# First attention of a two-layer kernel: key and value projections as three float16 products of split rows and split weights

## The chip, the cores and the metric

The kernel runs on one core of one Trainium2 chip. The metric is the device time of one execution in microseconds; the median of three runs is compared. TensorE is called PE in the rows, VectorE DVE, ScalarE ACT, GpSimd POOL and SyncE SP; PEld is TensorE's weight load. A projection here is a matrix product of the context rows with a weight matrix.

## The reference, cut to what matters

The program has four stages: attention to a context, a quantized feed-forward layer, a second attention, and a mixture of experts. Only the first stage is touched. For each of 32 batch elements it does this (56 query rows, 1500 context rows of 128 values, 16 heads of 16):

```python
y_dca = y[:, -DCA:, :]          # the last 16 context rows
y_main = y[:, :-DCA, :]         # 1484 rows
kv_dca = (y_dca @ Wkv_dca + bkv_dca).reshape(b, DCA, 2, H, HD)
k_dca = _ln(kv_dca[:, :, 0], kn_dca_w, kn_dca_b)
q = _ln((x @ Wq + bq).reshape(b, s1, H, HD), qn_w, qn_b)
kv = jnp.concatenate([y_main @ Wk + bk, y_main @ Wv + bv], axis=-1)
kv = kv.reshape(b, s2, H, 2 * HD)
k = _ln(kv[..., :HD], kn_w, kn_b)
v = kv[..., HD:]
ctx = _attn(qT, k.transpose(0, 2, 1, 3), v.transpose(0, 2, 1, 3))
ctx_dca = _attn(qT, k_dca..., v_dca...)
return (ctx + DCA_WEIGHT * ctx_dca) @ Wo + bo
```

The change touches `y_main @ Wk` and `y_main @ Wv`.

## The kernel before

One batch element (a "batch" below) is worked through in 12 slots; slot `j` computes the scores of 124 context rows on PE, ACT takes their exponential, and PE multiplies the exponentials of the slot before with the values. Between these, pieces of work for other batches are woven in by a table written by hand, `SLOTS0`: for each slot a list of pieces that stand between the scores and the values product, and a list of those behind it. PE, ACT and DVE each work through that same table in its order, each taking its own pieces; no engine passes over a piece that is not ready. Two batches, an even and an odd one, make one turn of a hardware loop; the first and the last pair of batches are written out apart, and a prologue prepares the first batch.

The pieces, where `.0`, `.1`, `.2` are the three blocks of 496 context rows (the third has the 16 special rows behind it):

- `T`: PE transposes the rows into a PSUM bank; ACT copies them to `ctx_t` in SBUF (line 950), in float32.
- `K0`, `K1`: the keys of one half of the heads, `wk` times `ctx_t`, a float32 product with 496 columns (line 844). ACT reads the bank twice, into `kc` and `ksq`.
- `V0`, `V1`: the mean square over a head by a product with `same_head`; ACT takes its logarithm into `krs`, later one exponential over the three blocks. POOL multiplies `kc` by `krs` (line 1145), DVE splits the keys into `key_hi` and `key_lo` (lines 1028, 1032), and SP's DMAs stack them.
- `W0`, `W1`: the values, for two chunks of 124 rows each, `ctx_t` times `wv`, a float32 product with 256 columns per chunk (line 855), which ACT copies out; `WD` is that of the 16 special rows.
- `M0` to `M7`: a product with 496 or 512 columns whose largest entry per row DVE finds (line 1041). Then `R` turns the negated maxima (`shift_col`) into two rows of `q_diag`, on which the scores of the next batch wait (`row_ready`).
- `SD`, `OT`, `C`, `Y`: the special rows' scores, and the end of the batch before.

T, K0 and V0 in the second half of the slots prepare the batch after next; K1, V1, W, WD, M and R prepare the next one.

PSUM has two banks for the scores, two for M, one for the values and a ring of three for the other pieces. A piece waits until the bank that it takes has been read by its reader. For M this means that the third of three in a row waits until DVE has read the first:

```python
def maxima_bank(m, b):
    return M + (3 * m + b) % 2
...
    at_least(pe, m_free, maxima_before(batch, m, b) - 1)
```

Besides its bank, `K0` waits until `T` of its block has been read (`behind`), and `V0` until `K0` has. `Ring` counts, for each reader, how many pieces it has read; `reader0` says who reads which piece ("a" for ACT, "v" for DVE, "m" for M).

The second attention has products of the changed kind already (lines 1950, 1965 to 1969): a high and a low float16 part on each side, and three products, high with high, high with low, low with high, added up in PSUM.

Of the kernel before, what the change touches and what calls it, by code (L numbers as in the profile page):

```python
# [19 lines left out]
F16 = mybir.dt.float16  # L20
# [4 lines left out]
P = 128  # L25
# [29 lines left out]

UP = 16.0
HPAIRS = HEADS // 2
PARTS = 3 * 2 * HD0
# [313 lines left out]
def layer0_memory(k, s):  # L372
    sb = lambda name, shape, dt=F32: k.sbuf(s, name, shape, dt)
    k.wk = sb("wk", [DC, D])
    k.wkv_d = sb("wkv_d", [DC, 2 * D])
    k.wv = sb("wv", [DC, D])
# [12 lines left out]
    k.bv_sum = sb("bv_sum", [P, 2])  # L389
    k.bo_b = sb("bo_b", [TT, D])  # L390
    k.q_stack = sb("q_stack", [PARTS, HPAIRS, TOK], F16)
    k.q_hi = sb("q_hi", [P, 2, TOK], F16)
    k.q_block = sb("q_block", [P, 2, 8, SEQ], F16)
    k.q_diag = [sb(f"q_diag{i}", [P, HPAIRS, 2, SEQ], F16) for i in range(2)]
    k.key_stack = [sb(f"key_stack{i}", [P, HPAIRS, 3, BANK], F16) for i in range(2)]
    k.key_hi = sb("key_hi", [P, 2, 3, BANK], F16)
    k.key_lo = sb("key_lo", [P, 2, 3, BANK], F16)
    with ExitStack() as tmp:
        k.wq = k.sbuf(tmp, "wq", [P, DK, D])
        k.wo0 = k.sbuf(tmp, "wo0", [P, DK, D])  # L400
# [12 lines left out]
    k.ctx_t = sb("ctx_t", [DC, 3, BANK])  # L413
    k.maxima = sb("maxima", [TT, HPAIRS, 4])
    k.shift_col = sb("shift_col", [TT, 2, HPAIRS], BF16)
    k.probs_d = sb("probs_d", [DCA, 2, HALF])
    k.rsum = sb("rsum", [TT, 2, HPAIRS])
    k.att_t = sb("att_t", [P, 2, 2, SEQ])


def setup(k):
# [3 lines left out]
    (ld_x, ld_small, ld_w, consts, pool_own, w_ready, pe_small, small_ready, q_full, q_cen, q_log,  # L425
     q_rstd, q_var, q_hat, q_done, vec, gates_rd, stacked, act_own, q_read) = k.sems(
        "ld_x", "ld_small", "ld_w", "consts", "pool_own", "w_ready", "pe_small", "small_ready",
        "q_full", "q_cen", "q_log", "q_rstd", "q_var", "q_hat", "q_done", "vec", "gates_rd",
        "stacked", "act_own", "q_read")
    GROUP = 4 * TT  # L430

    with nc.Block() as block:
# [76 lines left out]
        def _(v):  # L509
# [35 lines left out]
            for n in range(8):  # L545
# [12 lines left out]
                chain.settle()  # L558
                v.tensor_tensor(k.q_lo[part], k.q_all[part], k.q_hi[part], ALU.subtract).then_inc(q_read, 1)
            chain.mark(v.tensor_scalar(k.bias_w[:, 2:4], k.bias_c[:, 2:4], k.lnwb[:, 2:3], None, ALU.mult))  # L560
            chain.mark(v.tensor_scalar(k.bias_w[:, 4:6], k.bias_c[:, 4:6], k.lnwb[:, 4:5], None, ALU.mult))
# [40 lines left out]
        def _(a):  # L602
# [7 lines left out]
            for n in range(9):  # L610
                if n < 8:
                    h, buf = n // 4, n % 2
                    a.wait_ge(q_full, n + 1)
                    if n >= 2:
                        a.wait_ge(q_hat, n - 1)
                        a.wait_ge(q_var, n - 1)
                    src = k.bank(n % 2, (0, P), GROUP)
                    a.activation(k.qtmp[:, buf, :], src, ACT.Identity, bias=k.bias_c[:, h:h + 1]
                                 ).then_inc(act_own, 1)
                    a.activation(k.qsq[:, buf, :], src, ACT.Square, bias=k.bias_c[:, h:h + 1]  # L620
                                 ).then_inc(q_cen, 1)
# [85 lines left out]
def layer0_attention(k):  # L707
    nc, i = k.nc, k.i
    (full, free_a, free_v, m_full, m_free, s_full, shift_done, exp_done, pv_done, rstd, khat, hi_done, lo_done,
     q_forms, dup_rows, row_ready, o_read, rs_own, att_ready, resid_done, loaded, consts) = k.sems(  # L710
         *("a0_" + n for n in (
             "shared_full", "shared_free_a", "shared_free_v", "maxima_full", "maxima_free", "scores_full",
             "shift_done", "exp_done", "pv_done", "rstd", "khat", "hi_done", "lo_done", "q_forms", "dup_rows",
             "row_ready", "o_read", "rs_own", "att_ready", "resid_done", "loaded", "consts")))
    ring = Ring(full, {"a": free_a, "v": free_v},
# [31 lines left out]
    with nc.Block() as block:  # L747
# [43 lines left out]
        def _(pe):  # L791
# [31 lines left out]
            def piece(part, pair, odd, name, b, batch):  # L823
# [16 lines left out]
                elif name[0] == "K":  # L840
                    h = int(name[1])
                    for lo, hi, dca in spans(b):
                        w = k.wkv_d if dca else k.wk
                        last = pe.matmul(k.bank(at, (0, P), hi - lo, lo), w[:, h * P:(h + 1) * P],  # L844
                                         k.ctx_t[:, b, lo:hi], start=True, stop=True)
                elif name[0] == "V":
                    last = pe.matmul(k.bank(at, (0, P), BANK), k.same_head[:, :], k.ksq[:, b, :],
                                     start=True, stop=True)
                elif name == "WD":
                    last = pe.matmul(k.bank(at, (0, DCA), D), k.ctx_t[:, 2, SPAN0:BANK],  # L850
                                     k.wkv_d[:, D:2 * D], start=True, stop=True)
# [91 lines left out]
        def _(a):  # L943
            def piece(part, pair, odd, name, b, batch):
# [3 lines left out]
                if name == "T":  # L948
                    n = spans(b)[-1][1]
                    last = a.activation(k.ctx_t[:, b, 0:n], k.bank(at, (0, P), n), ACT.Identity)  # L950
                elif name[0] == "K":
                    h = int(name[1])
                    for lo, hi, dca in spans(b):
                        c = 4 if dca else 2
                        a.activation(k.kc[:, h, b, lo:hi], k.bank(at, (0, P), hi - lo, lo), ACT.Identity,
                                     scale=k.lnwb[:, c:c + 1], bias=k.bias_w[:, c + h:c + h + 1])
                        last = a.activation(k.ksq[:, b, lo:hi], k.bank(at, (0, P), hi - lo, lo), ACT.Square,  # L957
                                            bias=k.bias_c[:, c + h:c + h + 1])
                elif name[0] == "V":
# [4 lines left out]
                elif name[0] == "W":  # L964
                    last = read_values(lambda o, s: a.activation(o, s, ACT.Identity), name, b, 1 - odd, at)
                elif name == "SD":
# [19 lines left out]
            def body(part, pair):  # L986
                for odd in range(2):
                    batch = 2 * pair + odd
                    for j in range(CHUNKS):
# [9 lines left out]
                        for side in range(2):  # L999
                            for name, b in slot0(part, odd, j, side):  # L1000
                                if reader0(name) == "a":
                                    piece(part, pair, odd, name, b, batch)
# [4 lines left out]
            for turn, (odd, pieces) in enumerate(prologue0()):  # L1007
                for name, b in pieces:
                    if reader0(name) == "a":
                        piece("pro", 0, odd, name, b, odd - 2)  # L1010
# [6 lines left out]
        def _(v):  # L1017
# [32 lines left out]
            def piece(part, pair, odd, name, b, batch):  # L1050
# [5 lines left out]
                ring.wait_full(v, part, pair, key)  # L1056
                if name == "OT":
                    prev = batch - 1
# [40 lines left out]
            v.wait_ge(consts, CONSTS)  # L1099
            for h in range(2):  # L1100
                split_keys(0, h)
            for odd, pieces in prologue0():
                for name, b in pieces:
# [1505 lines left out]
```

## Time and profile before

| | |
|---|---|
| median of three runs | 3506.65 us (3504.34 to 3513.84) |
| the profiled execution | 3506.95 us, its span 3505.2 us |
| granted clock of TensorE, mean | 0.936 |
| PE busy | 2972.1 us (85%) |
| DVE busy | 2290.1 us (65%) |
| ACT busy | 2070.6 us (59%) |
| POOL busy | 1278.7 us (36%) |

The first attention takes the stretch from about 120 to 1525 us of the span. Busy is the time in which an engine has an instruction in work. On PE the instructions are pipelined and overlap, so what one of them costs is read from the distance of its start to the start of the next. The notation `x2` of a row in order of time counts instructions run together in one row; a float32 product shows as two of them.

### The profile page before, as it was taken

Reading aid. Unit: us, or ns where it says so; the run is one execution under the profiler, and the core shown is the slowest. Engines: PE = TensorE matmul, PEld = TensorE weight load, DVE = VectorE, ACT = ScalarE, POOL = GpSimd, SP = SyncE. Lnnn points to the kernel's source line nnn. Section 1 sums busy time; section 2 is a strip of 40 time slices with the busy share of each in tenths; the row PEclk is TensorE's granted clock in tenths of the full one; section 3 lists DMA queues with packets and bytes.
Section 4 is the critical chain, followed back from the end, with each engine's and each line's share of the span. In section 5 each row is a group of like instructions: output and inputs, shape, how many; then the busy total and the mean of one; then the engine's idle time right before and its main releaser. Section 6 shows DMA issues by size and latency. Waiting matters only on the chain. (4 is left out here: it accounts for less than half of the span.)

```text
span 3505.2 us, 88112 instructions
## 1 busy us (share of the span) xinstructions
PE 2972.1 (85%) x34164; PEld 2102.7 (60%) x34164; DVE 2290.1 (65%) x3329; ACT 2070.6 (59%) x2759; POOL 1278.7 (36%) x706
## 2 busy tenths in 40 slices
PE   3699999999999999962569999999999999999666
PEld 1266666666666666642335777777777777777555
DVE  6366666666666666658966877777777777777301
ACT  2477777777777777731334766666666666666210
POOL 6132222222222222221511555555555555555211
PEclk9799999999999999985779999999999999999778
DMA  1333333333333333330023111111111111110234
GB/s 36 77 79 76 75 74 73 75 74 75 73 75 75 75 73 77 73 100 0 0 77 149 63 48 47 47 47 47 46 46 46 46 46 46 46 46 15 71 121 127
DMA packets 138033, 223.96 MB, mean 64 GB/s; under 512 B 22391, under 2 KB 98968, under 8 KB 136505
## 3 DMA queue, kind: packets, MB, share of 16 engines
q1 hardware_dynamic: 135257, 215.00, 21.5%
q0 software_dynamic: 2528, 5.12, 0.5%
q8 instruction: 221, 3.62, 0.5%
q14 instruction: 27, 0.22, 0.0%
HBM read 119.59 MB, written 22.21 MB: 40 GB/s over the span
## 5 line engine op out<-in xcount | busy, mean ns | idle before, releaser
L2230 POOL TENSOR_TENSOR probs_lo<-probs,probs_hi 125x896 f16<-125x896 f32 x384 | 734.2, 1912 | 741.1 <-ACT probs_hi L2064 741.1
L2058 ACT ACTIVATE probs<-shifted,mask_bias 125x896 f32<-125x896 f32 x384 | 400.1, 1042 | 488.7 <-DVE shifted L2105 483.8
L1041 DVE TENSOR_REDUCE maxima<-psum 112x1 f32<-112x496 f32 (+1 forms) x1024 | 510.5, 544 | 176.4 <-PE psum L820 173.3
L1145 POOL TENSOR_TENSOR kc<-kc,krs 128x1536 f32<-128x1536 f32 x64 | 220.4, 3443 | 806.4 <-ACT krs L978 806.4
L1965 PE MATMUL psum<-rows_hi,probs_hi 125*128 125x129 f16 x2688 | 479.2, 221 | 18.2 <-POOL probs_lo L2230 11.4
L2152 DVE CUSTOM_DVE_ANT_0 masked<-psum,bias_row 128x1500 bf16<-128x1500 f32 x224 | 385.4, 1720 | 142.0 <-PE psum L1922 131.6
L1969 PE MATMUL psum<-rows_hi,probs_lo 125*128 125x129 f16 x2688 | 477.9, 221 | 0.0
L1967 PE MATMUL psum<-rows_lo,probs_hi 125*128 125x128 f16 x2688 | 477.1, 220 | 0.0
L994 ACT ACTIVATE probs<-psum 124x896 f32<-124x896 f32 x384 | 354.5, 923 | 185.4 <-PE psum L806 184.8
L2105 DVE TENSOR_TENSOR shifted<-psum,shift 125x896 f32<-125x896 f32 x384 | 417.5, 1087 | 60.8 <-PE psum L1950 60.4
L2064 ACT ACTIVATE probs_hi<-shifted,mask_bias 125x896 f16<-125x896 f32 x384 | 394.4, 1027 | 0.0
L1950 PE MATMUL psum<-q_hi,ctx_hi 128*125 128x448 f16 x768 | 279.9, 364 | 44.6 <-DVE shifted L2105 33.6
L806 PEld LDWEIGHTS psum<-q_diag,key_stack 128*124 128x124 f16 (+1 forms) x3328 | 246.7, 136 | 109.8 <-issue 74.8
L820 PE MATMUL psum<-key_hi,q_block 128*112 128x496 f16 (+1 forms) x768 | 280.4, 401 | 29.3 <-DVE maxima L1041 26.0
L1965 PEld LDWEIGHTS psum<-rows_hi,probs_hi 125*128 125x128 f16 x2688 | 263.3, 98 | 67.1 <-POOL probs_lo L2230 30.6
L806 PE MATMUL psum<-q_diag,key_stack 128*124 128x112 f16 (+1 forms) x3328 | 261.7, 224 | 48.8 <-issue 43.6
L1967 PEld LDWEIGHTS psum<-rows_lo,probs_hi 125*128 125x128 f16 x2688 | 264.3, 98 | 20.1 <-issue 0.2
L1950 PE MATMUL psum<-q_lo,ctx_hi 128*125 128x448 f16 x768 | 271.1, 353 | 0.0
L1950 PE MATMUL psum<-q_hi,ctx_lo 128*125 128x448 f16 x768 | 270.9, 353 | 0.0
L1969 PEld LDWEIGHTS psum<-rows_hi,probs_lo 125*128 125x128 f16 x2688 | 263.2, 98 | 0.0
L844 PE MATMUL psum<-ctx_t,wk 128*128 128x496 f32 x384 | 213.4, 642 | 8.6 <-ACT ksq L957 8.6
L1922 PE MATMUL psum<-ctx_hi,q_hi 128*128 128x500 f16 x672 | 180.5, 376 | 30.5 <-DVE resid L2162 24.1
(370 smaller groups left out, 5403.2 us busy)
## 6 DMA issues: line engine op xcount, KB each, us to landing
key_stack<-key_hi SPq DMA_DIRECT2D x512, 96.0 KB
key_stack<-key_lo SPq DMA_DIRECT2D x256, 96.0 KB
rows<-in_ctx_dram SPq DMA_DIRECT2D x32, 750.0 KB
bias_row<-bias_scratch SPq DMA_DIRECT2D x32, 750.0 KB, 4.0
rows_raw<-in_ctx_dram SPq DMA_DIRECT2D x96, 248.0 KB
w<-in_L_ffn_w_dram SPq DMA_DIRECT2D x16, 1024.0 KB, 7.7
q_hi_scratch<-q_stage_hi SPq DMA_DIRECT2D x4, 1792.0 KB, 5.7
q_lo_scratch<-q_stage_lo SPq DMA_DIRECT2D x4, 1792.0 KB, 9.5
```

Of the source, the lines that this page charges most:

```text
L806: last = pe.matmul(dst[:, (m % 4) * TT:(m % 4 + 1) * TT], k.key_stack[odd][:, m, b, cols], k.q_diag[odd][:, m, :, :], start=True, stop=True)
L994: a.activation(k.probs[j % 2][0:CH0, :, :], scores_bank((0, CH0)), ACT.Exp, scale=SCALE0 / (UP * UP)).then_inc(exp_done, 1)
L1041: last = v.tensor_reduce(k.maxima[:, m, c:c + 1], k.bank(maxima_bank(m, b), (0, TT), hi - lo, lo), AX.X, ALU.max)
L1950: last = pe.matmul(dst, ctx, q[odd][:, h * HALF:(h + 1) * HALF], start=(n == 0), stop=(n == 2))
L1965: pe.matmul(dst[:, t // 3, at:at + DC + 1], p_hi, rows_hi, start=(j == 0 and t % 3 == 0), stop=False, skip_group_check=True)
L1967: pe.matmul(dst[:, t // 3, at:at + DC], p_hi, rows_lo, start=False, stop=False, skip_group_check=True)
L1969: last = pe.matmul(dst[:, t // 3, at:at + DC + 1], p_lo, rows_hi, start=False, stop=(j == CHUNKS - 1), skip_group_check=True)
L2058: a.activation(k.probs[j % 2][0:CH1, :, :].rearrange("p h c -> p (h c)"), src, ACT.Exp, bias=bias, scale=SCALE1 / (UP * UP)).then_inc(p_do ...
L2064: a.activation(k.probs_hi[j % 3][:, :], src, ACT.Exp, bias=bias, scale=SCALE1 / (UP * UP)).then_inc(hi_done, 1)
L2105: v.tensor_tensor(k.shifted[j % 2][:, :, :], k.banks(S, 2, (0, CH1), HALF), k.shift1[odd][0:CH1, :].rearrange("p (h c) -> p h c", h=2), AL ...
L2152: v.tensor_tensor_reduce(k.masked[:, :, :], shared(3, (0, P), SPAN1), k.bias_row[:, :, :], 1.0, -3e38, ALU.add, ALU.max, k.max_f[:, m:m + ...
L2230: g.tensor_tensor(k.probs_lo[j % 3][:, :], k.probs[j % 2][0:CH1, :, :].rearrange("p h c -> p (h c)"), k.probs_hi[j % 3][:, :], ALU.subtrac ...
```

## The change

The rows are scaled by 16 and split into a high and a low float16 part, the two weights are scaled by 256 and split likewise, and every K and W product becomes three float16 products added up in PSUM. The weights are split once, by five instructions that DVE gets in the setup. For the rows, ACT now writes the high part (`rows_t_hi`), and DVE computes the low part from the PSUM bank and the high part (`rows_t_lo`), so a T bank counts as read when DVE has done that. The 16 special rows stay in float32: DVE copies them to `ctx_d`. The scale is taken off by ACT where it reads the K and W banks. In `SLOTS0`, M4.2 moves from behind T.0 in slot 8 to the end of slot 7, and M5.2 from the end of slot 8 to the head of slot 9. The DVE's split of the first batch's keys stands behind the prologue's first turn.

```diff
-          7: (["W1.2"], ["WD.0", "M4.0", "M4.1"]),
-          8: (["T.0", "M4.2", "T.1"], ["M5.0", "T.2", "M5.1", "M5.2"]),
-          9: (["K0.0", "M6.0"], ["M6.1", "K0.1", "M6.2"]),
+          7: (["W1.2"], ["WD.0", "M4.0", "M4.1", "M4.2"]),
+          8: (["T.0", "T.1"], ["M5.0", "T.2", "M5.1"]),
+          9: (["M5.2", "K0.0", "M6.0"], ["M6.1", "K0.1", "M6.2"]),
...
-    return "v" if name in ("OT", "R", "Y") else "a"
+    return "v" if name in ("T", "OT", "R", "Y") else "a"
...
-                    for lo, hi, dca in spans(b):
-                        w = k.wkv_d if dca else k.wk
-                        last = pe.matmul(k.bank(at, (0, P), hi - lo, lo), w[:, h * P:(h + 1) * P],
-                                         k.ctx_t[:, b, lo:hi], start=True, stop=True)
+                    cols = slice(h * P, (h + 1) * P)
+                    for n, (w, ctx) in enumerate(((k.wk_hi, k.rows_t_hi), (k.wk_hi, k.rows_t_lo),
+                                                  (k.wk_lo, k.rows_t_hi))):
+                        last = pe.matmul(k.bank(at, (0, P), SPAN0), w[:, cols], ctx[:, b, :],
+                                         start=(n == 0), stop=(n == 2))
+                    if b == 2:
+                        last = pe.matmul(k.bank(at, (0, P), DCA, SPAN0), k.wkv_d[:, cols], k.ctx_d[:, :],
+                                         start=True, stop=True)
...
-                        last = pe.matmul(k.bank(at, (0, CH0), D, n * D), k.ctx_t[:, cb, c:c + CH0],
-                                         k.wv[:, :], start=True, stop=True)
+                        for t, (ctx, w) in enumerate(((k.rows_t_hi, k.wv_hi), (k.rows_t_hi, k.wv_lo),
+                                                      (k.rows_t_lo, k.wv_hi))):
+                            last = pe.matmul(k.bank(at, (0, CH0), D, n * D), ctx[:, cb, c:c + CH0], w[:, :],
+                                             start=(t == 0), stop=(t == 2))
...
                 if name == "T":
-                    n = spans(b)[-1][1]
-                    last = a.activation(k.ctx_t[:, b, 0:n], k.bank(at, (0, P), n), ACT.Identity)
-                elif name[0] == "K":
+                    a.activation(k.rows_t_hi[:, b, :], k.bank(at, (0, P), SPAN0), ACT.Identity, scale=UP
+                                 ).then_inc(ctx_hi_done, 1)
+                    return
+                if name[0] == "K":
...
+                if name == "T":
+                    v.wait_ge(ctx_hi_done, 3 * (batch + 2) + b + 1)
+                    last = v.scalar_tensor_tensor(out=k.rows_t_lo[:, b, :], in0=k.bank(at, (0, P), SPAN0), scalar=UP,
+                                                  in1=k.rows_t_hi[:, b, :], op0=ALU.mult, op1=ALU.subtract)
+                    if b == 2:
+                        last = v.tensor_copy(k.ctx_d[:, :], k.bank(at, (0, P), DCA, SPAN0))
+                    last.then_inc(free_v, 1)
```

On PE, from M4.0 to the scores of slot 9 (L820 is M, L806 the scores, L835 and L838 are T, L798 the values product), the first odd batch has this order before:

```order
L820 MATMUL psum<-key_hi,q_block 112x496 x2
L806 MATMUL psum<-q_diag,key_stack 124x112 x8
L835 MATMUL psum<-ident,rows_raw 128x124 x4
L820 MATMUL psum<-key_hi,q_block 112x512
L835 MATMUL psum<-ident,rows_raw 128x124 x4
L798 MATMUL psum<-probs,values_b 17x56 x16
L820 MATMUL psum<-key_hi,q_block 112x496
L835 MATMUL psum<-ident,rows_raw 128x124 x4
L838 MATMUL psum<-ident,rows_d 128x16
L820 MATMUL psum<-key_hi,q_block 112x496
L820 MATMUL psum<-key_hi,q_block 112x512
L806 MATMUL psum<-q_diag,key_stack 124x112 x8
```

The same stretch of PE in the changed kernel, to the first of the three products of K0.0 (M is line 829 there, the scores 815, T 844 and 847, the values product 807, K 854):

```order
L829 MATMUL psum<-key_hi,q_block 112x496 x2
L829 MATMUL psum<-key_hi,q_block 112x512
L815 MATMUL psum<-q_diag,key_stack 124x112 x8
L844 MATMUL psum<-ident,rows_raw 128x124 x8
L807 MATMUL psum<-probs,values_b 17x56 x16
L829 MATMUL psum<-key_hi,q_block 112x496
L844 MATMUL psum<-ident,rows_raw 128x124 x4
L847 MATMUL psum<-ident,rows_d 128x16
L829 MATMUL psum<-key_hi,q_block 112x496
L815 MATMUL psum<-q_diag,key_stack 124x112 x8
L829 MATMUL psum<-key_hi,q_block 112x512
L854 MATMUL psum<-rows_t_hi,wk_hi 128x496
```

M4.2, the one with 512 columns, has come to stand directly behind M4.0 and M4.1 and ahead of the scores of slot 8, and M5.2 behind the scores of slot 9.

On DVE, the second half of a batch before, from the second half of the key split to the row for the next batch's scores:

```order
L1032 SCALAR_TENSOR_TENSOR key_lo<-kc,lnwb,key_hi 128x3x496
L1032 SCALAR_TENSOR_TENSOR key_lo<-kc,lnwb,key_hi 128x16
L1041 TENSOR_REDUCE maxima<-psum 112x1 x16
L1046 TENSOR_REDUCE shift_col<-maxima 112x8
L1047 TENSOR_REDUCE shift_col<-maxima 112x8
L1070 TENSOR_SCALAR q_diag<-psum 2x448 x2
```

And the same in the changed kernel:

```order
L1051 SCALAR_TENSOR_TENSOR key_lo<-kc,lnwb,key_hi 128x3x496
L1051 SCALAR_TENSOR_TENSOR key_lo<-kc,lnwb,key_hi 128x16
L1060 TENSOR_REDUCE maxima<-psum 112x1 x4
L1078 SCALAR_TENSOR_TENSOR rows_t_lo<-psum,rows_t_hi 128x496 x2
L1060 TENSOR_REDUCE maxima<-psum 112x1
L1078 SCALAR_TENSOR_TENSOR rows_t_lo<-psum,rows_t_hi 128x496
L1081 COPY ctx_d<-psum 128x16
L1060 TENSOR_REDUCE maxima<-psum 112x1 x11
L1065 TENSOR_REDUCE shift_col<-maxima 112x8
L1066 TENSOR_REDUCE shift_col<-maxima 112x8
L1096 TENSOR_SCALAR q_diag<-psum 2x448 x2
```

Three computations of the low part and a small copy have come in among the 16 reductions of M4 to M7: two of them ahead of M5.0, one and the copy ahead of M5.1.

## Rows read from the trace of the kernel before

**Rows 1.** Busy time by window: one odd batch, and what follows a loop turn.

```profile
core 0: us, PE busy (x) PEld busy (x) DVE busy (x) ACT busy (x) POOL busy (x), PEclk, DMA share, GB/s
903.40:943.80 40.40, 39.37 (x626) 25.84 (x624) 28.00 (x49) 31.71 (x51) 11.22 (x5) 1.00 0.33 80
...
951.40:956.80 5.40, 5.36 (x51) 3.42 (x52) 0.62 (x1) 4.06 (x5) 1.78 (x1) 0.52 0.16 45
```

**Rows 2.** PE in order of time in the second attention: start, length, instruction.

```profile
2000.89 0.35 PE L1950 MATMUL psum<-q_lo,ctx_hi 128*125 128x448 f16 x1
2001.08 0.22 PE L1965 MATMUL psum<-rows_hi,probs_hi 125*128 125x129 f16 x1
2001.14 0.22 PE L1967 MATMUL psum<-rows_lo,probs_hi 125*128 125x128 f16 x1
```

**Rows 3.** PE in order of time, slots 6 to 9 of that odd batch, and R.

```profile
929.98 1.09 PE L855 MATMUL psum<-wv,ctx_t 128*124 128x256 f32 x4
931.00 0.59 PE L798 MATMUL psum<-probs,values_b 124*17 124x56 f32 x32
...
932.57 0.63 PE L820 MATMUL psum<-key_hi,q_block 128*112 128x496 f16 x2
933.03 0.61 PE L806 MATMUL psum<-q_diag,key_stack 128*124 128x112 f16 x8
933.47 0.60 PE L835 MATMUL psum<-ident,rows_raw 124*128 124x124 f32 x4
...
934.13 0.59 PE L835 MATMUL psum<-ident,rows_raw 124*128 124x124 f32 x4
...
935.17 0.42 PE L820 MATMUL psum<-key_hi,q_block 128*112 128x496 f16 x1
935.42 0.59 PE L835 MATMUL psum<-ident,rows_raw 124*128 124x124 f32 x4
...
936.61 0.61 PE L806 MATMUL psum<-q_diag,key_stack 128*124 128x112 f16 x8
937.06 1.06 PE L844 MATMUL psum<-ctx_t,wk 128*128 128x496 f32 x2
937.95 0.37 PE L820 MATMUL psum<-key_hi,q_block 128*112 128x496 f16 x1
...
944.26 0.41 PE L860 MATMUL psum<-ident_bf,shift_col 112*2 112x112 bf16 x5
```

**Rows 4.** All engines in order of time, slots 0 to 3 of that batch.

```profile
907.51 0.91 ACT L994 ACTIVATE probs<-psum 124x896 f32<-124x896 f32 x1
...
909.87 3.45 POOL L1145 TENSOR_TENSOR kc<-kc,krs 128x1536 f32<-128x1536 f32 x1 [16.50 <-ACT krs L978]
...
913.10 1.10 PE L844 MATMUL psum<-ctx_t,wk 128*128 128x496 f32 x2 [0.51 <-ACT ksq L957]
...
919.12 0.68 DVE L1041 TENSOR_REDUCE maxima<-psum 112x1 f32<-112x496 f32 x1
919.78 0.59 PE L820 MATMUL psum<-key_hi,q_block 128*112 128x496 f16 x2
```

**Rows 5.** ACT in order of time, slots 8 and 9.

```profile
933.67 0.92 ACT L994 ACTIVATE probs<-psum 124x896 f32<-124x896 f32 x1 [0.63 <-PE psum L806]
934.49 1.05 ACT L950 ACTIVATE ctx_t<-psum 128x496 f32<-128x496 f32 x2
936.21 0.60 ACT L950 ACTIVATE ctx_t<-psum 128x512 f32<-128x512 f32 x1 [0.67 <-PE psum L838]
```

**Rows 6.** DVE in order of time, from M4.0.

```profile
933.02 2.06 DVE L1041 TENSOR_REDUCE maxima<-psum 112x1 f32<-112x496 f32 x4 [1.18 <-PE psum L820]
```

**Rows 7.** Groups by line, 300 to 1400 us: count, busy us, mean ns of one.

```profile
L1032 DVE SCALAR_TENSOR_TENSOR key_lo<-kc,lnwb,key_hi 128x1488 f16<-128x1488 f32 x51 | 90.2, 1769 | 1.8
L1063 DVE TENSOR_TENSOR parts<-psum,rsum 112x256 f32<-112x256 f32 x26 | 11.0, 424 | 0.9
```

**Rows 8.** The end of the setup in order of time.

```profile
98.38 0.22 DVE L561 TENSOR_SCALAR bias_w<-bias_c,lnwb 128x2 f32<-128x2 f32 x1
...
105.28 0.59 SPq L451 DMA_DIRECT2D q_stack<-q_lo  x1
```

More of the change, by code:

```diff
@@ L56 @@
 UP = 16.0
+W_UP = 256.0
 HPAIRS = HEADS // 2
@@ L373, in layer0_memory @@
     sb = lambda name, shape, dt=F32: k.sbuf(s, name, shape, dt)
-    k.wk = sb("wk", [DC, D])
+    k.wk_hi, k.wk_lo, k.wv_hi, k.wv_lo = (sb(n, [DC, D], F16) for n in ("wk_hi", "wk_lo", "wv_hi", "wv_lo"))
     k.wkv_d = sb("wkv_d", [DC, 2 * D])
-    k.wv = sb("wv", [DC, D])
     k.wo_par = sb("wo_par", [P, 2, D])
@@ L399, in layer0_memory @@
         k.wq = k.sbuf(tmp, "wq", [P, DK, D])
+        k.wk, k.wv = (k.sbuf(tmp, n, [DC, D]) for n in ("wk", "wv"))
         k.wo0 = k.sbuf(tmp, "wo0", [P, DK, D])
@@ L412, in layer0_memory @@
     k.rows_d = sb("rows_d", [DCA, DC])
-    k.ctx_t = sb("ctx_t", [DC, 3, BANK])
+    k.rows_t_hi, k.rows_t_lo = (sb(n, [DC, 3, SPAN0], F16) for n in ("rows_t_hi", "rows_t_lo"))
+    k.ctx_d = sb("ctx_d", [DC, DCA])
+    k.lnw_main = sb("lnw_main", [P, 1])
     k.maxima = sb("maxima", [TT, HPAIRS, 4])
@@ L559, in _ @@
                 v.tensor_tensor(k.q_lo[part], k.q_all[part], k.q_hi[part], ALU.subtract).then_inc(q_read, 1)
+            v.wait_ge(w_ready, 4)
+            for w, hi, lo in ((k.wk, k.wk_hi, k.wk_lo), (k.wv, k.wv_hi, k.wv_lo)):
+                chain.mark(v.tensor_scalar(hi[:, :], w[:, :], W_UP, None, ALU.mult))
+                chain.settle()
+                chain.mark(v.scalar_tensor_tensor(out=lo[:, :], in0=w[:, :], scalar=W_UP, in1=hi[:, :],
+                                                  op0=ALU.mult, op1=ALU.subtract))
+            chain.mark(v.tensor_scalar(k.lnw_main[:, :], k.lnwb[:, 2:3], 1.0 / (UP * W_UP), None, ALU.mult))
             chain.mark(v.tensor_scalar(k.bias_w[:, 2:4], k.bias_c[:, 2:4], k.lnwb[:, 2:3], None, ALU.mult))
@@ L617, in _ @@
                     src = k.bank(n % 2, (0, P), GROUP)
-                    a.activation(k.qtmp[:, buf, :], src, ACT.Identity, bias=k.bias_c[:, h:h + 1]
-                                 ).then_inc(act_own, 1)
+                    a.activation(k.qtmp[:, buf, :], src, ACT.Identity, bias=k.bias_c[:, h:h + 1])
                     a.activation(k.qsq[:, buf, :], src, ACT.Square, bias=k.bias_c[:, h:h + 1]
@@ L849, in piece @@
                 elif name == "WD":
-                    last = pe.matmul(k.bank(at, (0, DCA), D), k.ctx_t[:, 2, SPAN0:BANK],
+                    last = pe.matmul(k.bank(at, (0, DCA), D), k.ctx_d[:, :],
                                      k.wkv_d[:, D:2 * D], start=True, stop=True)
@@ L955, in piece @@
                         a.activation(k.kc[:, h, b, lo:hi], k.bank(at, (0, P), hi - lo, lo), ACT.Identity,
-                                     scale=k.lnwb[:, c:c + 1], bias=k.bias_w[:, c + h:c + h + 1])
+                                     scale=k.lnwb[:, c:c + 1] if dca else k.lnw_main[:, :],
+                                     bias=k.bias_w[:, c + h:c + h + 1])
                         last = a.activation(k.ksq[:, b, lo:hi], k.bank(at, (0, P), hi - lo, lo), ACT.Square,
+                                            scale=1.0 if dca else 1.0 / (UP * W_UP),
                                             bias=k.bias_c[:, c + h:c + h + 1])
@@ L964, in piece @@
                 elif name[0] == "W":
-                    last = read_values(lambda o, s: a.activation(o, s, ACT.Identity), name, b, 1 - odd, at)
+                    scale = 1.0 if name == "WD" else 1.0 / (UP * W_UP)
+                    last = read_values(lambda o, s: a.activation(o, s, ACT.Identity, scale=scale), name, b, 1 - odd, at)
                 elif name == "SD":
@@ L1008, in _ @@
                 for name, b in pieces:
-                    if reader0(name) == "a":
+                    if name == "T" or reader0(name) == "a":
                         piece("pro", 0, odd, name, b, odd - 2)
@@ L1099, in _ @@
             v.wait_ge(consts, CONSTS)
-            for h in range(2):
-                split_keys(0, h)
-            for odd, pieces in prologue0():
+            for turn, (odd, pieces) in enumerate(prologue0()):
+                for h in range(2 if turn == 1 else 0):
+                    split_keys(0, h)
                 for name, b in pieces:
```

12 lines of the change are left out of this document (6 added, 6 removed).

## The prediction, made before the changed kernel ran

> **What bounds the kernel now.** The windows come first: in an odd batch of the first attention PE is busy 39.37 of 40.40 us, ACT 31.71, DVE 28.00 [rows 1]. That looks like a kernel bound by PE. The trace in order of time says something less simple, and I read it engine by engine. In slots 0 to 3 a chain off PE sets the pace: the exponential of slot 0 on ACT at 907.51, POOL's normalisation of the keys from 909.87 to 913.32, the key split on DVE, and the first maximum of M0.0 only at 919.12 [rows 4]. PE meanwhile waits once for ACT (0.51 us ahead of K1.2, because `ksq` of K1.1 still holds the bank), and its M0.1 and M0.2 stand at 919.78 [rows 4]. From M0.2 to M4.0 PE has one thing after another, and the products W0.2 to W1.2 lie on its path. From M4.0 at 932.57 to R at 944.26, 11.69 us, PE still leads, and DVE has gaps (1.18 us ahead of M4.0) [rows 3, 6]. So what a shorter product is worth depends on the slot.
>
> The Trainium skill (Trainium Kernel Development and Optimization, section Performance Expectations) calls matmul busy time a bad metric of nearness to the limit, as matmuls are pipelined. The trace agrees: the 39.37 us hold waits such as that ahead of K1.2, of which the row shows only the part that outlasts the last product's modelled end.
>
> **The price of a product.** A float32 K product takes PE from 937.06 to 937.95, 0.89 us; a W piece of two chunks from 929.98 to 931.00, 1.02 us [rows 3]. Split products run in the second attention already: 0.19 us from start to start at 448 columns, 0.06 at 129 [rows 2], so the columns set the time: 0.19 / 448 x 496 = 0.21 at 496 columns, 0.11 at 256. A new K piece is 3 x 0.21 = 0.63 us, a new W piece 6 x 0.11 = 0.66, both plus up to 0.15 at the change to other work, which the old distances hold too. I take 0.23 saved per K (bounds 0.11 and 0.26) and 0.21 per W (bounds 0.21 and 0.36). With 6 of each per batch PE has 2.6 us less to do, 6.5% of a batch.
>
> **The price of the low part.** No row of before shows it. The same operation from SBUF costs 1769 / 3 = 0.59 us for 496 elements; a product of two tensors from PSUM costs 0.424 us for 256, which scaled up is 0.82 [rows 7]. A reduction of 496 elements from the same PSUM takes 0.68 [rows 4]. I take 0.67 long and 0.59 from start to start, near the reduction since it reads the same bank shape; 0.59 and 0.82 are the bounds. By the Trainium skill (VectorE: DVE Perf Modes, section Mode 1×) one result per cycle at 0.96 GHz is the fallback for operands in PSUM; worked out from it, an estimate, 496 results take 0.52 us. The sum by it would be about 6 us lower than mine; the rows of the same length are all above it. ACT's high part replaces a copy of the same shape; I keep that copy's 0.58 (1.05 for two, pipelined) [rows 5].
>
> **Step A, slots 0 to 3** (K1.0 to K1.2, W0.0, W0.1 get shorter). The chain that ends in the first maximum does not contain them: it hangs on the scores of slot 0. K1.2 keeps waiting for ACT, and longer. M0.2 needs the bank of M0.0, read at 919.12 + 0.68 = 919.80; it ran at about 919.99. So of 1.1 us saved on PE 0.14 arrives. The exception is an even batch behind a loop turn in which the clock fell: from 951.40 to 956.80 PE ran at a granted 0.52, about the 1.2 GHz level, after it had stood idle at the turn [rows 1]. There products cost double and PE leads; I give it 1.2 us (bounds 0.14 and 1.6, all of the saving), in half of the 15 turns (bounds none and all).
>
> **Step B, M0.2 to M4.0** (W0.2, W1.0, W1.1, W1.2): 4 x 0.21 = 0.84 us, all on the path. DVE's gap of 1.18 us ahead of M4.0 can take in as much [rows 6]; if that were gone, this gain would end there.
>
> **Step C, M4.0 to R.** Here things are added. Times count from M4.0 on PE (932.57).
>
> - M4.2 now stands directly behind M4.1 and takes M4.0's bank. DVE starts M4.0 0.45 us after PE (933.02) and reads for 0.67, so M4.2 can go at 1.18; PE is ready at 0.46. A stall of 0.72 us, and the scores of slot 8 queue behind it: they start at 1.4 where they started at 0.46 (933.03) [rows 3, 6].
> - T.0 then starts at 1.85, T.1 at 2.3. ACT does the exponential of slot 8 first, 0.64 us behind the scores (933.67 against 933.03), and the high part 0.82 later [rows 3, 5]: from 2.9, done at 3.5 for T.0 and 3.95 for T.1.
> - DVE stands idle from the end of M4.2 (about 2.4) to 3.5, then does low, low, M5.0, low, copy, M5.1, since its order is fixed: low parts from 3.5 to 4.75, M5.0 to 5.35, the third (its high part is done at 5.0: T.2 at 3.6 plus 0.79 from 935.42 to 936.21 [rows 3, 5], plus 0.6) to 5.95, M5.1 to 6.6.
> - PE: M5.0 at 3.35, T.2, M5.1, scores of slot 9 at 4.5 (before: 4.04 at 936.61, with M5.2 already done). M5.2 waits for M5.0's bank, free at 5.35; K0.0 starts at 5.6 (before 4.49); M6.0 waits for M5.1's, free at 6.6, and starts at 6.65 (before 5.38) [rows 3].
> - From M6.0 to R the rest takes 944.26 - 937.95 = 6.31 us less two K0 pieces at 0.23: 5.85. R comes at 12.5 instead of 11.69: **0.8 us later**. The third K0 is already in it.
>
> Late next is R, and with it the row for the scores of the next batch, so the 0.8 us go on to the next slot 0.
>
> **Small things.** Five splitting instructions on DVE in the setup start behind 98.38, and SP issues DMAs of queries until 105.28 [rows 8]; at about 0.4 us each they hide there, and would cost 2 us if they did not. The prologue's K and W pieces save about 9 x 0.23 + 6 x 0.21 = 3.3 us; two low parts stand in its path, 1.3: I take -2.
>
> **The sum.** T, K0 and V0 run in 30 of the batches behind the prologue. Per batch -0.14 - 0.84 + 0.8 = -0.18; x 30 = -5.4. Behind half the turns 1.2 - 0.14 = 1.06 more: x 7.5 = -8. Prologue -2. Together -15.4 on the profiled 3506.95: **3491 us**. The median of the runs, 3506.65, is 0.3 us below the profiled time, so the prediction stands for it too.
>
> **The rivals.**
>
> 1. *PE bounds everything, and all the saving arrives.* For it: 39.37 of 40.40 us busy. Against it: the fixed chain of slots 0 to 3 and DVE's order in slot 8. 2.6 x 30 + 2 = 80 us: 3427. Chance 0.12.
> 2. *Slower: DVE's new work and the wait ahead of M4.2 are wholly on the path.* Place: M4.0 to R. Price: 0.72 + 3 x 0.59 + 0.1 for the copy - 0.69 for three shorter K0 = +1.9 us instead of +0.8. Per batch +0.92, x 30 = +28, less 8 and 2: 3525. It decides from the point where R comes more than 0.98 us later than 11.69 behind M4.0, that is at 12.7, as far as no clock has fallen. For it: the M bank's double wait leaves PE nothing else to do. Against it: DVE has idle time in that stretch. Chance 0.21.
> 3. *Nothing measurable.* The low part costs its upper bound, 0.82: three of them are 0.5 to 0.7 us more per batch, +15 to +21: 3506 to 3512. Or the clock falls behind no turn: 3499. Chance 0.22.
> 4. My forecast, between about 3465 and 3496: 0.45.
>
> By over 0.3% (10.5 us; about what a measurement of this kernel can tell from no change) faster are the forecast and rival 1: 0.57; within it 0.22; slower 0.21. The forecast's own range is 3465 to 3496. The range that leaves out most of rival 1 and the far part of rival 2 goes from 3455 to 3528.
>
> **What will show it.** K pieces at about 0.65 us and W pieces at 0.7; PE waiting longer ahead of K1.2 for `ksq`, and for `maxima` ahead of M4.2, M5.2 and M6.0; DVE's low part at 0.67 us and an idle stretch of about 1.1 ahead of the first; the odd batch at 40.2 us, where 40.40 was. PE less busy by 80 us while the span moves by 15 would be the sign that the chain, not PE, sets the time. I am wrong if R comes 11.4 us behind M4.0 or sooner (then much more arrives), or if the first maximum of M0.0 moves towards slot 0 (then step A has another cause than I read).

## The result: slower, by a stage that the change does not touch

The changed kernel takes 3582.05 us (median, 3576.08 to 3583.24), the kernel before 3506.56 beside it: ratio 1.0222, 95% interval 1.0201 to 1.0243. The profiled span is 3580.3 us, the mean granted clock 0.925. 3491 us was forecast, and slower was given 0.21; direction and range are both wrong. In the experiments below a time that has no ratio beside it is that of a single execution.

In time order the two traces differ first in the expected sense. DVE starts the last running maximum of the first attention (`shift_col`) at 1479.36 us where it was 1504.98, 25.6 us earlier. Then the second attention, whose code is the same, loses 104 us, and from its end on the distance stays at +75 to +78. The page of the profile after shows it in two places, PE's busy time against its share, and the queue that loads instructions (packets, MB, share); the last line is the queue before:

```profile
PE 2939.4 (82%) x34740; PEld 2094.0 (58%) x34740; DVE 2363.6 (66%) x3462; ACT 2052.5 (57%) x2759; POOL 1279.2 (36%) x706
...
q8 instruction: 331, 5.42, 0.7%
```

```profile
q8 instruction: 221, 3.62, 0.5%
```

PE is busy 33 us less and the kernel is 75 us longer; the instruction queue carries 331 packets where it carried 221. The difference lies in the second attention: from 2000 to 3300 us the queue has 122 packets in the changed kernel and 10 in the kernel before, so some nine come at each turn of the loop. What PE waited for in the second attention's loop (total us, times, longest) leads the list of waits with a row that the kernel before does not have. After, then before:

```profile
PE psum L1976 <- issue: 69.7, 26, 4.3
```

```profile
PE psum L1950 <- DVE shifted L2105: 27.5, 67, 0.5
```

"issue" means that no semaphore was outstanding. PE in order of time at a loop turn, after and then before, shows where it sits: between the last piece of one turn and the first scores of the next, at the branch.

```profile
2030.59 0.98 PE L1959 MATMUL psum<-ident,heads_n 128*128 128x128 f32 x7 [0.35 <-ACT shift L2066]
2035.83 0.40 PE L1976 MATMUL psum<-q_hi,ctx_hi 128*125 128x448 f16 x1 [4.25 <-issue]
...
2036.54 0.58 PE L1976 MATMUL psum<-q_hi,ctx_hi 128*125 128x448 f16 x1
2036.91 0.58 PE L1976 MATMUL psum<-q_hi,ctx_lo 128*125 128x448 f16 x1
```

```profile
2057.09 0.98 PE L1933 MATMUL psum<-ident,heads_n 128*128 128x128 f32 x7 [0.35 <-ACT shift L2040]
2057.91 0.35 PE L1950 MATMUL psum<-q_hi,ctx_hi 128*125 128x448 f16 x1
2058.10 0.35 PE L1950 MATMUL psum<-q_hi,ctx_lo 128*125 128x448 f16 x1
```

The record of PE's branch instruction, which jumps back to the start of the loop's body, lasts 0.21 to 0.22 us at each of the 13 turns before and 3.7 to 4.8 us after. Behind the pause the products stand 0.37 us apart (2036.54 to 2036.91) instead of 0.19. In 6 us windows behind a turn the PEclk column, the granted clock, goes with it; after, behind one turn of the second and then two of the first attention, and before, behind one of the second:

```profile
2130.23:2136.23 6.00, 4.20 (x23) 3.06 (x24) 1.09 (x1) 0.14 (x1) 0.00 (x0) 0.50 0.30 122
...
1019.00:1025.00 6.00, 5.19 (x54) 3.33 (x55) 0.62 (x1) 3.98 (x5) 1.62 (x1) 0.51 0.12 34
1105.12:1111.12 6.00, 4.85 (x97) 3.38 (x97) 0.84 (x2) 4.42 (x6) 2.05 (x1) 1.00 0.13 39
```

```profile
2144.21:2150.21 6.00, 5.52 (x53) 4.67 (x52) 4.47 (x3) 4.74 (x5) 3.24 (x3) 1.00 0.27 89
```

After the idle stretch the granted clock falls to the 1.2 GHz level: 0.50 to 0.57 behind all 13 turns of the second attention, 1.00 before. A turn of the whole loop takes 94.8 us instead of 86.8; 5.4 of the 8 are waits of this kind (69.7 us in 13 turns, two in each). I put the rest, 2.7 us, down to the low clock; no run parts the two. 13 x 8 = 104.

The rows that answer to [rows 3], PE in slots 7 to 9 of an odd batch and R:

```profile
914.26 0.28 PE L870 MATMUL psum<-wv_hi,rows_t_hi 128*124 128x256 f16 x1
914.38 0.27 PE L870 MATMUL psum<-wv_lo,rows_t_hi 128*124 128x256 f16 x1
...
916.59 0.62 PE L829 MATMUL psum<-key_hi,q_block 128*112 128x496 f16 x2
917.77 0.42 PE L829 MATMUL psum<-key_hi,q_block 128*112 128x512 f16 x1 [0.56 <-DVE maxima L1060]
918.03 0.61 PE L815 MATMUL psum<-q_diag,key_stack 128*124 128x112 f16 x8
918.48 1.02 PE L844 MATMUL psum<-ident,rows_raw 124*128 124x124 f32 x8
...
921.99 0.42 PE L829 MATMUL psum<-key_hi,q_block 128*112 128x512 f16 x1 [0.25 <-DVE maxima L1060]
922.25 0.37 PE L854 MATMUL psum<-rows_t_hi,wk_hi 128*128 128x496 f16 x1
922.46 0.37 PE L854 MATMUL psum<-rows_t_lo,wk_hi 128*128 128x496 f16 x1
...
923.23 0.42 PE L829 MATMUL psum<-key_hi,q_block 128*112 128x496 f16 x1 [0.19 <-DVE maxima L1060]
...
929.18 0.41 PE L875 MATMUL psum<-ident_bf,shift_col 112*2 112x112 bf16 x5
```

DVE there, answering to [rows 6], and ACT's high part ahead of it:

```profile
919.49 1.05 ACT L964 ACTIVATE rows_t_hi<-psum 128x496 f16<-128x496 f32 x2
```

```profile
920.10 1.25 DVE L1078 SCALAR_TENSOR_TENSOR rows_t_lo<-psum,rows_t_hi 128x496 f16<-128x496 f32 x2 [1.11 <-ACT rows_t_hi L964]
921.27 0.66 DVE L1060 TENSOR_REDUCE maxima<-psum 112x1 f32<-112x496 f32 x1
921.86 0.66 DVE L1078 SCALAR_TENSOR_TENSOR rows_t_lo<-psum,rows_t_hi 128x496 f16<-128x496 f32 x1
```

Slots 0 to 3 [rows 4] keep their chain: POOL's normalisation starts 3.14 us behind slot 0's scores in both kernels (895.11 and 891.97 after), K1.2 waits for `ksq` still, M0.0 is reduced at 904.24, 15.78 us behind the running maximum ahead of it where it was 15.70.

```profile
898.34 0.38 PE L854 MATMUL psum<-rows_t_hi,wk_hi 128*128 128x496 f16 x1 [0.56 <-ACT ksq L974]
```

### The profile page after: what moved, and what is told of

It is laid out like the page before. It is cut to its first block and busy times, and to the rows that moved or that the text cites. A ratio compares the mean times of both kernels' runs of the same rounds, so it can differ in the third digit from the quotient of the medians.

```text
span 3580.3 us, 89576 instructions
## 1 busy us (share of the span) xinstructions
PE 2939.4 (82%) x34740; PEld 2094.0 (58%) x34740; DVE 2363.6 (66%) x3462; ACT 2052.5 (57%) x2759; POOL 1279.2 (36%) x706
## 3 DMA queue, kind: packets, MB, share of 16 engines
q8 instruction: 331, 5.42, 0.7%
## 5 line engine op out<-in xcount | busy, mean ns | idle before, releaser
L1991 PE MATMUL psum<-rows_hi,probs_hi 125*128 125x129 f16 x2688 | 490.9, 224 | 16.8 <-POOL probs_lo L2256 10.0
L1995 PE MATMUL psum<-rows_hi,probs_lo 125*128 125x129 f16 x2688 | 489.7, 224 | 0.0
L1993 PE MATMUL psum<-rows_lo,probs_hi 125*128 125x128 f16 x2688 | 488.8, 223 | 0.0
L1976 PE MATMUL psum<-q_hi,ctx_hi 128*125 128x448 f16 x768 | 289.8, 377 | 84.4 <-issue 46.1
L829 PE MATMUL psum<-key_hi,q_block 128*112 128x496 f16 (+1 forms) x768 | 293.4, 406 | 63.0 <-DVE maxima L1060 58.0
L1976 PE MATMUL psum<-q_lo,ctx_hi 128*125 128x448 f16 x768 | 280.0, 365 | 23.7 <-issue 23.7
L1976 PE MATMUL psum<-q_hi,ctx_lo 128*125 128x448 f16 x768 | 280.8, 366 | 0.0
L1976 PEld LDWEIGHTS psum<-q_hi,ctx_hi 128*125 128x125 f16 x768 | 107.5, 140 | 191.1 <-DVE shifted L2131 111.9
```

Of the source, the lines that this page charges most:

```text
L1976: last = pe.matmul(dst, ctx, q[odd][:, h * HALF:(h + 1) * HALF], start=(n == 0), stop=(n == 2))
L1991: pe.matmul(dst[:, t // 3, at:at + DC + 1], p_hi, rows_hi, start=(j == 0 and t % 3 == 0), stop=False, skip_group_check=True)
L1993: pe.matmul(dst[:, t // 3, at:at + DC], p_hi, rows_lo, start=False, stop=False, skip_group_check=True)
L1995: last = pe.matmul(dst[:, t // 3, at:at + DC + 1], p_lo, rows_hi, start=False, stop=(j == CHUNKS - 1), skip_group_check=True)
```

## The experiments

**Theory.** What is slow is the place of PE's code in its program. Counted in the program's text (a float16 product is two instructions of PE, its weights and its columns, a float32 one four), the second attention's loop body has 1623 instructions in both kernels and began 10985 instructions into PE's program; the change adds 216 ahead of it, so it begins at 11201. A packet of the instruction queue is 5.42 MB / 331 = 16.4 kB. The Trainium skill (Runtime: NRT & Kernel Launch, section Instruction fetch mechanics) says that PE holds 2048 instructions and is refilled in blocks of 256, 16 KiB each. The trace agrees with that block, by the size of a packet. The body is 6.34 blocks: by its place it touches 7 or 8, and the theory is that with 8 the turn has to fetch again. **Rivals:** a longer program is dearer wherever it grows; or the changed code itself (memory layout, contention, clock) slows the later stage.

**Moving the code.** One edit serves six runs: small products into a bank nobody reads, at the head of PE's program of the second attention. N is 108 on the kernel before; 52, 128, 83 and 109 on the changed one, and in a sixth run 52 stand behind that attention instead. No other engine's code changes.

```diff
             pe.wait_ge(consts, 3)
+            for n in range(N):
+                pe.matmul(k.bank(4, (0, 64), 8), k.ident_bf[:, 64 * (n % 2):64 * (n % 2 + 1)], k.ident_bf[:, 0:8],
+                          start=True, stop=True)
             unit("pro", -1, 1, "T", turns.number("pro", 0, "T"), -1)
```

The kernel before, moved (N = 108):

> The kernel before, with 108 small matmuls of a bank that nobody reads at the head of TensorE's program of the second attention: they lengthen it there by 215 instructions, so that the loop behind them begins where it begins in the changed kernel (11200 instructions into TensorE's program instead of 10985). First theory (TensorE's code place): the loop's turns, 0.2 us each in the kernel before, become 3.7 to 4.8 us and 7 to 8 us is lost at each of the 13 turns, so the time is about 3507 + 104 + 5 for the added work = 3610 us, and the instruction queue has about 110 packets more (some 330 instead of 221). Rival (the changed code or its data cause it: memory layout, contention, clock): the time stays at 3506 to 3513 and the turns at 0.2 us.

3607.48 us; turns of 3.5 to 4.6 us.

The changed kernel, moved (N = 52), called the moved kernel below:

> The changed kernel, with 52 of the same matmuls at the same place: the second attention's loop begins 103 instructions later than in the changed kernel (11304 in TensorE's program), 0.40 of a 256-instruction block. First theory (the turn is cheap where the 1623 instructions of the body lie in 7 blocks of 256 and dear where they touch 8): the turns fall back to 0.2 us, the loss of 104 us goes and the gain of the first attention stays: 3582 - 104 = 3478 us, range 3473 to 3490, faster than both. Rival (a longer program is dearer, wherever its parts lie): 3582 us or more. Rival (the changed code itself): 3582 to 3587 us.

3477.12 us, ratio 0.9937 (0.9919 to 0.9956), turns of 0.21 us: faster than both.

Moved by a whole block (N = 128), and with the 52 products behind the loop:

> The changed kernel with 128 of these matmuls: the loop begins 255 instructions later, which is one block of 256 less one, so it lies against the blocks as in the changed kernel. First theory: turns of 3.7 to 4.8 us as in the changed kernel, 3582 to 3590 us. Rival (anything that moves the loop further, or the pause that the added work makes, heals it): near 3480 us.

> The changed kernel with the 52 matmuls behind the second attention instead of ahead of its loop: the program is as long as the one with 52 ahead, but the loop stays where it is. First theory: 3582 to 3588 us, turns of 3.7 to 4.8 us. Rival (the program's whole length, or the added matmuls themselves, heal it): near 3480 us.

3579.23 and 3586.44 us, turns of 3.4 to 4.6 us in both. The waits of PE in the second attention's loop, of the kernel before moved, and the instruction queues of that kernel and of the moved changed one:

```profile
PE psum L1950 <- issue: 42.5, 13, 4.0
...
PE psum L1965 <- issue: 23.1, 13, 3.2
```

```profile
q8 instruction: 342, 5.60, 0.7%
```

```profile
q8 instruction: 215, 3.52, 0.4%
```

From 2000 to 3300 us the queue has 122 packets in the kernel before moved and 9 in the moved kernel. So the old kernel is made slow and the changed one fast by place alone; length and the changed code are excluded. Two more places, 0.40 and 0.60 of a block:

> The changed kernel with 83 small matmuls ahead of the second attention's loop, which then begins 0.40 of a block of 256 instructions behind a multiple of 256 (counted from the first instruction of TensorE's program that is seen in the kernel's text). First theory (the body of 6.34 blocks is cheap at every place where it touches 7 blocks, which are two thirds of all places; cheap so far at 0.91 and 0.16, dear at 0.75): cheap still, 3474 to 3482 us. Rival (only the places near the start of a block are cheap): dear, 3580 us.

> The same with 109 matmuls: the loop begins 0.60 of a block behind a multiple of 256. First theory: with the start of the blocks at 0.09 to 0.25 of a block ahead of my count, the body ends past its seventh block here and touches 8: dear, 3578 to 3590 us. Rival (only a narrow zone near 0.75 is dear): 3475 to 3485 us.

3481.19 us, cheap as expected; 3526.39 us, between the two forecasts. At 0.60 eight of the 13 turns are dear (4.0 to 5.6 us) and five cheap:

```profile
PE psum L1976 <- issue: 34.8, 8, 5.0
```

There the queue has 81 packets from 2000 to 3300 us. Over all runs cheap are 0.91, 0.03, 0.16, 0.26 and 0.40 of a block, dear is 0.75 (four kernels), mixed 0.60. The count does not tell where a block begins. If the blocks begin so that 0.09 to 0.25 has to be added to these places, seven against eight blocks gives the five cheap places and the dear one; that shift is fitted and not measured, and it would make 0.60 dear at every turn. So it is shown that the place decides and that code is fetched at the dear turns; the rule of seven and eight blocks is argued, and why one place goes both ways stays open.

**The branch of the first attention.** Its body has 2675 instructions before and 2747 after, more than 8 blocks at any place, and its branch takes 3.3 to 5.1 us in all these kernels. What PE waited for there at the turns, after and then before:

```profile
PE psum L815 <- issue: 35.9, 13, 3.1
```

```profile
PE psum L806 <- issue: 43.6, 13, 4.3
```

PE's loop written out, on the moved kernel:

```diff
-            pair_loop(pe, body)
+            body("first", 0)
+            for pair in range(1, PAIRS - 1):
+                body("mid", pair)
+            body("last", PAIRS - 1)
```

> The moved kernel with TensorE's loop over pairs of batches in the first attention written out in full (the other engines keep theirs): no branch is left there, and TensorE's program there is 14 times as long. First theory (what an even batch of the loop takes above an odd one, 44.4 to 40.25 us, is the branch's 3.3 to 3.7 us and the lower clock behind it, both the price of the code fetched again at the branch): the even batches fall to 40.3 us and 13 x 4.1 = 54 us are gained: 3424 us, range 3415 to 3435. Rival (the code's fetch costs as much in a straight line as at a branch): 3470 to 3485 us, or slower. Rival (only the clock's part or only the wait's part goes): 3430 to 3465 us.

3434.53 us, ratio 0.9799 (0.9783 to 0.9816). The row "issue" is gone from PE's waits there, the granted clock is 1.00 from 330 to 1410 us (0.98 in the moved kernel), and even batches, those behind a turn, fall from 44.8 to 41.68 us, all of it ahead of M0.0: 3.1 us a turn, not 4.1. The time lies at the edge of the first theory's range and within that of the last rival, but wait and low clock are both gone. The 1.4 us that are left above an odd batch lie between M0.0 and M4.0, where the kernel before has them too (table below), and are no price of the branch. That same page of the Trainium skill calls a taken branch outside the loaded window a stall and long straight code mostly hidden; the trace agrees on both, though a window of two pages, as it says, would make the turn of the kernel before dear, 6.34 blocks back; it takes 0.21 us, and the measurement decides.

**The two pieces at their old places**, on the moved kernel:

```diff
-          7: (["W1.2"], ["WD.0", "M4.0", "M4.1", "M4.2"]),
-          8: (["T.0", "T.1"], ["M5.0", "T.2", "M5.1"]),
-          9: (["M5.2", "K0.0", "M6.0"], ["M6.1", "K0.1", "M6.2"]),
+          7: (["W1.2"], ["WD.0", "M4.0", "M4.1"]),
+          8: (["T.0", "M4.2", "T.1"], ["M5.0", "T.2", "M5.1", "M5.2"]),
+          9: (["K0.0", "M6.0"], ["M6.1", "K0.1", "M6.2"]),
```

> The moved kernel (the changed one with 52 small matmuls ahead of the second attention's loop, 3477 us), with the two maximum pieces back at the places that they had before: M4.2 behind T.0, M5.2 at the end of slot 8. First theory (the prediction's step C, by which M4.2 at the end of slot 7 makes TensorE wait 0.72 us for VectorE ahead of the next scores): the scores of slot 8 come 0.7 us earlier, the running negated maximum of the batch up to 0.7 us earlier, and 32 batches give 0 to 22 us: 3455 to 3477 us, 3466 in the middle. Rival (the stall only moves, since VectorE must make the same maxima and the same low parts between there and the batch's end): 3470 to 3482 us, and the maximum 12.6 us behind M4.0's product as in the changed kernel. Rival (the low part now queues behind M4.2 and M5.2, and the keys behind it): slower, up to 0.6 us a batch, 3496 us.

3469.67 us, ratio 0.9892 (0.9875 to 0.9908); odd batches 39.98 us instead of 40.25. PE from M4.0 of one:

```profile
997.49 0.63 PE L829 MATMUL psum<-key_hi,q_block 128*112 128x496 f16 x2
997.95 0.61 PE L815 MATMUL psum<-q_diag,key_stack 128*124 128x112 f16 x8
998.40 0.60 PE L844 MATMUL psum<-ident,rows_raw 124*128 124x124 f32 x4
998.83 0.38 PE L829 MATMUL psum<-key_hi,q_block 128*112 128x512 f16 x1
...
1002.57 0.42 PE L829 MATMUL psum<-key_hi,q_block 128*112 128x512 f16 x1 [0.74 <-DVE maxima L1060]
```

The stall ahead of the scores is gone (they start 0.46 us behind M4.0, not 1.44), but M5.2 now waits longer for DVE, 0.74 us where it was 0.25: of the 0.72 us 0.27 arrive.

**The low part made short**, 8 of its 496 columns (the others are set to zero once, so part of the computation is left out), on the moved kernel:

```diff
-                    last = v.scalar_tensor_tensor(out=k.rows_t_lo[:, b, :], in0=k.bank(at, (0, P), SPAN0), scalar=UP,
-                                                  in1=k.rows_t_hi[:, b, :], op0=ALU.mult, op1=ALU.subtract)
+                    last = v.scalar_tensor_tensor(out=k.rows_t_lo[:, b, 0:8], in0=k.bank(at, (0, P), 8), scalar=UP,
+                                                  in1=k.rows_t_hi[:, b, 0:8], op0=ALU.mult, op1=ALU.subtract)
```

> The moved kernel with VectorE's low part made for 8 of the 496 columns only, the others left at zero from the start: the same instructions, waits and order, but each low part of VectorE about 0.1 us instead of 0.67 (the products with low rows are of zeros; this leaves out part of the computation). First theory (the prediction's step C: the low part lies on the path to the batch's maximum because VectorE is what the slots 8 to 11 wait for): 3 x 0.5 = 1.5 us less of VectorE per batch, of which 0.8 to 1.5 us shows, 25 to 45 us in all: 3432 to 3452 us. Rival (VectorE has slack there, and the chain is ScalarE's or TensorE's): 3470 to 3480 us.

3453.13 us, ratio 0.985 (0.9834 to 0.9867), one us past the edge of the first theory. The first two low parts of a batch:

```profile
1323.37 0.17 DVE L1078 SCALAR_TENSOR_TENSOR rows_t_lo<-psum,rows_t_hi 128x8 f16<-128x8 f32 x1 [1.11 <-ACT rows_t_hi L964]
1323.85 0.17 DVE L1078 SCALAR_TENSOR_TENSOR rows_t_lo<-psum,rows_t_hi 128x8 f16<-128x8 f32 x1 [0.31 <-ACT rows_t_hi L964]
```

Of the 1.5 us, 0.74 arrive, just short of the 0.8 that was expected at the least: odd batches take 39.51 us, and DVE now waits 0.31 for ACT's second high part.

**Fewer products**, on the moved kernel, one instead of three for keys and values, and then for the values alone; both leave out the products with low parts. The cut for the values, that for the keys being alike (with both, 12 small products take the place of the 52, so that the second loop lies at 0.16 of a block as before):

```diff
-                        for t, (ctx, w) in enumerate(((k.rows_t_hi, k.wv_hi), (k.rows_t_hi, k.wv_lo),
-                                                      (k.rows_t_lo, k.wv_hi))):
-                            last = pe.matmul(k.bank(at, (0, CH0), D, n * D), ctx[:, cb, c:c + CH0], w[:, :],
-                                             start=(t == 0), stop=(t == 2))
+                        last = pe.matmul(k.bank(at, (0, CH0), D, n * D), k.rows_t_hi[:, cb, c:c + CH0], k.wv_hi[:, :],
+                                         start=True, stop=True)
```

> The moved kernel with one product instead of three for the keys and the values (high rows by high weights; the two products with low parts are left out, so this is part of the computation): 5.1 us less of TensorE per batch (12 x 0.209 for the keys, 24 x 0.109 for the values), with the second attention's loop at the same place against the blocks of 256 instructions. First theory (the first attention waits for the chain over ScalarE, VectorE and GpSimd, not for TensorE): the odd batches keep their 40.25 us to 0.3 us; only the even ones, behind the branch at a low clock, gain, by up to 1 us in 15: 3455 to 3475 us. Rival (TensorE sets the first attention's time): 5.1 x 30 = 153 us less, 3324 us.

3426.43 us: neither. Odd batches fall by 1.55 us on the mean, 0.90 of it ahead of M4.0. The first theory left out step B of the prediction, in which PE sets the pace ahead of M4.0; the values alone test that by slots.

> The moved kernel with one product instead of three for the values alone (24 x 0.109 = 2.6 us less of TensorE per batch; the two products with low parts are left out there, so this is part of the computation); the keys keep three. With one product for both, a batch went from 40.25 to 38.28 us, of which 1.3 us came ahead of M4.0 and 0.66 behind M6. First theory (the slots 3 to 7, ahead of M4.0, wait for TensorE, where the values' pieces lie; the slots 8 to 11 wait for VectorE and the keys' pieces): M4.0's reduction 1.3 us earlier, the rest of the batch unchanged at 11.7 us, odd batches of 38.9 us, 3477 - 32 x 1.3 = 3435 us, range 3428 to 3445. Rival (the keys' products at the start of the batch make the first gain too): M4.0 less than 0.7 us earlier, odd batches of 39.6 us or more, 3455 us.

3435.49 us. DVE, from one running maximum to the next in an odd batch, with M4.0 between:

```profile
1277.81 0.18 DVE L1063 TENSOR_REDUCE shift_col<-maxima 112x8 bf16<-112x24 f32 x1
...
1304.85 1.94 DVE L1058 TENSOR_REDUCE maxima<-psum 112x1 f32<-112x496 f32 x4
...
1316.52 0.18 DVE L1063 TENSOR_REDUCE shift_col<-maxima 112x8 bf16<-112x24 f32 x1
```

M4.0 comes at 27.04 here and at 27.26 on the mean of the odd batches (28.58 in the moved kernel), R 11.67 behind it as there; M0.0 is no earlier. So between M0.0 and M4.0 PE sets the pace; behind M4.0, where no values' product stands, nothing changes.

**Written out, with the old places:**

> The written-out kernel (3434.5 us) with M4.2 and M5.2 back at their old places as well. First theory (the two gains add: 0.27 us per batch came from the places in the moved kernel, 40.25 to 39.99 us): 3434.5 - 32 x 0.25 = 3426 us, range 3422 to 3430, the fastest of all. Rival (without the branch's low clock the places make no difference): 3432 to 3437 us.

3427.76 us, ratio 0.9797 (0.9772 to 0.9822); spans 3426.3 against 3432.4 us, odd batches 39.98, even 41.40. By its own time and its batches it is the fastest of the kernels that compute everything, though the ratio alone does not part it from the written-out kernel.

## Why the prediction was wrong

Means over the loop's 12 odd and 13 even batches, in us from the start of the running maximum of the batch ahead to the start of DVE's reductions of M0.0 and M4.0 and of this batch's own maximum:

| | M0.0 | M4.0 | R's maximum |
|---|---|---|---|
| odd, before | 15.71 | 29.60 | 40.38 |
| odd, after | 15.78 | 28.60 | 40.28 |
| even, before | 20.59 | 35.91 | 46.68 |
| even, after | 19.17 | 33.42 | 45.10 |

- *The price of a product* held: three keys' products 0.21 apart (922.25, 922.46), the values' 0.11 (914.26, 914.38). So did *the price of the low part*: two in 1.25, the second 0.59 behind the first.
- *Steps A and B* together: -1.00 us at M4.0 in odd batches, -0.98 forecast. Parted as the prediction parts them, at M0.2 on PE (16.58 us before, 16.51 after), A gave -0.07 (-0.14 forecast) and B -0.93 (-0.84). M0.0 itself did not come earlier (+0.07).
- *Step C* held nearly row by row: M4.2 at 1.18 behind M4.0 (1.18 forecast), scores 1.44 (1.4), T.0 1.89 (1.85), high part 2.90 (2.9), low part 3.51 (3.5), M5.2 5.40 (5.4), K0.0 5.66 (5.6), M6.0 6.64 (6.65), R 12.59 (12.5). The runs add that of the 0.72 us stall only 0.27 is the place's own.
- *The sum's term "behind half the turns"* was too small: -1.58 us in each of 13 even batches, 20 us, where -0.18 each and -8 stood. M0.0 comes 1.42 earlier on the mean of all 13. The clock fell behind every one of the loop's 13 turns, where the sum had half of 15: in 6 us windows of the kernel before it was at 0.50 to 0.54 behind 6 turns and at 0.72 behind the other 7. After, it was at 0.51 to 0.52 behind 3, at 0.72 behind 6 and at 1.00 behind 4; why it falls less is open. Not all of the 1.42 is the shorter products': the branch record, of which the prediction says nothing, is shorter too, 3.61 us on the mean instead of 4.11. The prologue gave -3 (-2).
- **The sum itself failed.** "Together -15.4" has terms for the first attention, setup and prologue alone and takes every later stage as it was. It gave no reason for that and had no term for where PE's code lies. Measured are -25.6 where it had -15.4, and +104 where it had nothing, which the moved kernels show to be the price of the place. The moved kernel's 3477 us lie within the forecast's own range, 3465 to 3496, but with twice the gain in the even batches that the sum had for them. Rival 2 had the sign but not the mechanism: R came 12.59 us behind M4.0, short of its 12.7, and the first attention got faster. PE less busy by 80 us, named as a sign, shows as 33 in the changed kernel, whose products run longer at the low clock, and as 74 in the moved one (2897.9 us).

## What to carry to other kernels

When a change adds or drops instructions ahead of a loop that it does not touch, list the loop's branch records and the instruction queue's packets, before and after: 0.2 us against 4, and a step in the packets, tell whether the loop's code is fetched again. Where it is, a few idle instructions ahead of the loop test it and may mend it, and writing out a long body is worth a try; here that took the changed kernel from 1.022 to 0.980 of the time before. A gain that is forecast in one stage needs the later stages looked at as well, even with no line changed there.

## What the runs showed of the hardware

- A loop body of 1623 instructions of PE turns in 0.21 us or in 3.4 to 4.8 us, by where it begins. In the changed kernel each dear turn costs 8 us in all: 5.4 us of waits, and behind them a granted clock of 0.50 to 0.57 in the next 6 us.
- Each dear turn brings some nine packets of 16.4 kB on the instruction queue (122 in the second attention against 9 or 10).
- Written out, the code of PE's loop in the first attention is fourteen times as long; it runs without a wait for code, and the instruction queue carries fewer packets (191 against 215).
- At one place the same turn goes both ways, eight times dear (4.0 to 5.6 us) and five times cheap.
